# One weight-quantization unit after each of three query blocks instead of three after each head

## The diff under test

In the attention loop the three units that followed each head's last query block become one unit after each of the query blocks 1, 2 and 3. The number of units and their order stay as they are, as do the three units at the start of each group's Q part and the four at the end.

```diff
@@ -705,9 +705,9 @@
                     out=o_sp[h, :, qb * 512:(qb + 1) * 512], in_=ot_b[qpar][:]),
                     f"osp{hq % 2}"))
                 hq += 1
-            for _ in range(3):
-                wq_emit_load(1)
-                wq_emit_quant(1)
+                if qb >= 1:
+                    wq_emit_load(1)
+                    wq_emit_quant(1)
         q_proj_last[grp] = last_qproj[0]
```

## The computation

```python
def attn(X, Wq, bq, Wk, bk, Wv, bv, Wo, bo):        # B=8, S=2048, D=2048, 16 heads of 128
    Q = (X @ Wq.T + bq).reshape(B, S, H, d_head) * scale
    K = (X @ Wk.T + bk).reshape(B, S, H, d_head) * scale
    V = (X @ Wv.T + bv).reshape(B, S, H, d_head)
    scores = einsum('bqhd,bkhd->bhqk', Q, K)         # causal
    attn = softmax(where(tril, scores, -inf))
    return einsum('bhqk,bkhd->bqhd', attn, V).reshape(B, S, D) @ Wo.T + bo

def weight_quant(w):                                 # ternary weights
    s = clip(mean(abs(w)), EPS, None)
    return clip(round(w / s), -1.0, 1.0) * s

def ffn(h, w_up, w_down):                            # w_up 4096x2048, w_down 2048x4096
    h = square(relu(act_quant(h) @ weight_quant(w_up).T))
    return act_quant(h) @ weight_quant(w_down).T

x = x + layernorm(attn(layernorm(x), ...))
x = x + layernorm(ffn(layernorm(x), w_up, w_down))
```

## Where the time went without the edit

| | before |
|---|---|
| median of 3 runs | 6112.64 us (6101.88 to 6118.26) |
| the profiled execution's own time | 6086.32 us |
| its span, slowest core (all cores) | 6084.7 us (6005.4 to 6084.7) |
| TensorE (PE) matmul busy | 2886.9 us, 47% |
| VectorE (DVE) busy | 1890.3 us, 31% |
| ScalarE (ACT) busy | 824.1 us, 14% |
| granted TensorE clock, mean | 0.770 |
| chain of waits, by engine | PE 38%, DVE 17%, DMA 16%, ACT 12% |

### One profiled run, no edit

How to read it: one execution, slowest core, us unless ns; L and a number is a source line. 1 busy time by engine, 2 the same in 40 slices (tenths; PEclk the granted TensorE clock), 3 DMA queues, 4 the chain that set the end, 5 groups by cost and what they waited for, 6 DMA issues and landing times.

```text
span 6084.7 us, 34301 instructions; the slowest of 8 cores (6005.4 to 6084.7 us)
## 1 busy us (share of the span) xinstructions
PE 2886.9 (47%) x10388; PEld 1094.1 (18%) x10388; DVE 1890.3 (31%) x2752; ACT 824.1 (14%) x929; POOL 380.3 (6%) x716
## 2 busy tenths in 40 slices
PE   0000455443744445643437444426847746575376
PEld 0000121111311112211113111102313312232132
DVE  1145031111131211222121321123456365363663
ACT  1100001111001112011110012110011112111110
POOL 0001110000110000100001100010000000000000
PEclk9999966666856667777678677757868878887788
DMA  5677420011120111201111111212134344533443
GB/s 93 99 226 230 98 55 26 34 35 36 33 53 35 35 35 34 49 28 41 35 35 38 45 35 35 83 69 107 49 104 114 111 138 105 161 108 97 127 114 120
DMA packets 358600, 472.12 MB, mean 78 GB/s; under 512 B 161553, under 2 KB 317201, under 8 KB 337681
## 3 DMA queue, kind: packets, MB, share of 16 engines
q0 software_dynamic: 69136, 251.74, 14.7%
q1 hardware_dynamic: 289282, 218.19, 13.4%
HBM read 385.92 MB, written 83.89 MB: 77 GB/s over the span
## 4 chain that ended last, share of the span: by engine, by line
PE 38%; DVE 17%; DMA 16%; ACT 12%; issue 6%; DVEq 4%; SPq 3%; POOL 3%; ACTq 0%; POOLq 0%
PE psB L1045 6%; ACT pt L645 6%; PE psB L473 4%; PE psB L435 4%; PE psB L1171 4%; PE psB L559 4%; DMA xt<-x 3%; DMA wqch<-wdnt 3%; DMA wqch<-wupt 3%; PE psB L789 3%; PE psB L666 3%; DVE tq_bf L387 2%; DMA qfm_ar<-qtile 2%; PE psB L505 2%; PE psA L632 2%
## 5 line engine op out<-in xcount | busy, mean ns | idle before, releaser
L1045 PE MATMUL psB<-wsl_f,qfm_ar 128*128 128x512 bf16 x2048 | 473.4, 396 | 358.4 <-DMA qfm_ar<-qtile 358.4
L1171 PE MATMUL psB<-wsl_f,qfm_ar 128*128 128x512 bf16 x2048 | 496.8, 408 | 265.9 <-DMA qfm_ar<-qtile 218.2
L645 ACT ACTIVATE pt<-psA,negC 128x1024 bf16<-128x1024 f32 x320 | 356.6, 1114 | 722.1 <-PE psA L636 719.9
L666 PE MATMUL psB<-pt,ones_bf 128*128 128x512 bf16 x320 | 152.3, 476 | 587.8 <-DVEq L91 326.9
L655 DVE TENSOR_TENSOR pt<-pt,strip 128x512 bf16<-128x512 bf16 x256 | 97.4, 422 | 1011.8 <-ACT pt L645 1011.8
L585 PE MATMUL psB<-sq_t,ones_f 128*128 128x512 f32 x128 | 86.5, 763 | 569.0 <-DVEq L91 569.0
L559 PE MATMUL psB<-y_fm,wsl 128*128 128x512 bf16 x1024 | 282.0, 438 | 134.3 <-DVEq L91 134.3
L1045 PEld LDWEIGHTS psB<-wsl_f,qfm_ar 128*128 128x128 bf16 x2048 | 205.9, 101 | 625.9 <-issue 404.7
L435 PE MATMUL psB<-y_fm,wsl 128*128 128x512 bf16 x1024 | 229.5, 388 | 179.0 <-DVEq L91 124.0
L1171 PEld LDWEIGHTS psB<-wsl_f,qfm_ar 128*128 128x128 bf16 x2048 | 210.4, 104 | 552.3 <-issue 346.5
L789 PE MATMUL psB<-wo_bf,y_fm 128*128 128x512 bf16 x1024 | 272.6, 434 | 61.2 <-DVEq L91 55.0
(11 more groups left out here) (159 smaller groups left out, 3223.1 us busy)
## 6 DMA issues: line engine op xcount, KB each, us to landing
wsl_f<-tup_sp SPq DMA_DIRECT2D x512, 128.0 KB, 2.7
wsl_f<-tdn_sp SPq DMA_DIRECT2D x512, 128.0 KB, 2.8
wch<-wupt POOLq DMA_DIRECT2D x16, 2048.0 KB, 8.7
wch<-wdnt POOLq DMA_DIRECT2D x32, 1024.0 KB, 5.6
wqch<-wupt POOLq DMA_DIRECT2D x32, 1024.0 KB, 5.7
wqch<-wdnt POOLq DMA_DIRECT2D x32, 1024.0 KB, 5.8
xt<-x SPq DMA_DIRECT2D x16, 1024.0 KB, 12.4
tup_sp<-tq_bf POOLq DMA_DIRECT2D x128, 128.0 KB, 2.2
```

The lines of the kernel that those rows point to most:

```text
L645: exp_done[(hq, u)] = p.op("scalar", lambda e, sb=sb: e.activation(out=p_t[sb][:], in_=S2[sb][:, 0:1024], func=ACT.Exp, bias=negC[:], scal ...
L666: p.op("tensor", lambda e, sb=sb, u=u: e.matmul(PS[5][:, :], ones_bf[:, :], p_t[sb][:, 0:512], start=(u == 0), stop=False))
L1045: t_mm = p.op("tensor", lambda e, par=par, c=c, t=t, j=j: e.matmul(PS[par][:, :], q1fm[:, c * 512 + t * 128: c * 512 + (t + 1) * 128], wsl ...
L1171: t_mm = p.op("tensor", lambda e, par=par, c=c, t=t, s=s: e.matmul(PS[par][:, :], q2fm[:, c * 512 + t * 128: c * 512 + (t + 1) * 128], wsl ...
```

## On the chip

Run time went down by 7.2%.

| | before | after |
|---|---|---|
| median of 10 runs each | 6121.38 us | 5672.1 us |
| ratio of the runs, 95% interval | | 0.9276 (0.924 to 0.9311) |
| profiled execution, slowest core's span | 6084.7 us (core 3) | 5702.4 us (core 1) |
| TensorE / VectorE busy | 2886.9 / 1890.3 us | 2938.5 / 1890.0 us |
| granted TensorE clock, mean of core 3 / core 1 | 0.770 | 0.782 |

The time fell by 7.2%: 6121.38 x (1 - 0.9276) = 443 us, and by the interval 422 to 465 us. The ratio and its interval are of the fast runs alone; two of the ten after, in which one die ran at a lower granted clock, count in the median only. VectorE does the same work as before; only its place in the order has changed.

A forecast was written before the change was run, and what follows sets the result against it. The prediction took VectorE's weight units at each head's end to bound the kernel: 6113 us less 431 us gives 5682 us, plus some 8 us for late loads gives 5690 us, range 5630 to 5735 us.

The forecast's parts named there:

- What bounds the head's end: At a head's end: three weight units in VectorE's program order hold back next Q chunk's evacuation; TensorE idles 39.06 us.
- That the moved units fit: Behind query blocks 1 and 2: a 13.47 us unit fits VectorE's idle 17.90, 19.74 or 14.12 us before first masks.
- The sum: At 16 head ends, group ends and stage's end included, 26.9 us each leave the path: 431 us, giving 5682 us.
- The 8 us that the prediction took back for late loads: In attention's shortest gaps under a microsecond is left, so some 8 us are added back: 5690 us.
- The clock: TensorE after shorter pauses may return at higher rate (16 matmuls 3.62, not 5.75 us): few tens of us either way.
- The other side: In attention, moved units run past the gaps, 32 stay exposed, each new pause costs 2.13 us: 6181 us; slower chance 0.01.

## Review

### Why the prediction was right

The forecast was 5690 us, within 5630 to 5735; measured were 5672.1 us. The main cause of the gain is that two of the three weight units that stood on VectorE between a head's last query block and the next head's Q evacuation now run in stretches of attention in which TensorE and ScalarE need nothing from VectorE. On one and the same core TensorE's waits for this fell by 427.5 us and its span by 432.1 us.

- **What bounds the head's end.** The prediction put it to VectorE's program order: three units, each about 8.5 us of waiting for a load and 5 us of work, hold back the evacuation of a Q chunk that is already multiplied. That held. The idle time there fell from 39.06 to 11.27 us at a head's end. Two sides were tested. With one unit moved instead of two, the gain was 212 us (one run), half. With the units left in place and the loads issued one unit ahead, 24.72 us of idle remained and the kernel took 5782.25 us, a ratio of 0.9479: the load's latency is a good part of a unit's length, but the next unit then waits for the stores of the one before. In the profile of the kernel after, a load of 1 MB landed 5.6 us after its issue (median) and a store of 128 KB after 2.2 us. The Trainium skill's page "DMA: Bandwidth & Descriptors", section "Anatomy of one DMA — SWDGE (gpsimd) path", gives a fixed 2.0 us plus bytes over 436 GB/s; that makes an estimate of 2.3 us for the store, which the trace agrees with (2.2 us), and 4.4 us for the load, which took longer here (5.6 us).
- **That the moved units fit.** The prediction compared 13.47 us for a unit with idle stretches of 14 to 20 us before the first masks. They fit whole: TensorE's wait for masks stayed at 326 us, and the smallest slack left before a block's first mask was 1.94 us on the slowest core. A unit right behind an evacuation is even shorter than the 13.47 us between two units of a burst, because GpSimd doesn't issue four stores (2.13 us) ahead of its load: VectorE waited 6.9 us for it and not 8.6, and was done some 12.5 us after the evacuation began. That place matters and not only the count was shown by two units behind query block 1 and none behind block 2: the second ran past the first mask, the wait for masks grew by 162.5 us on one core, and the kernel took 5850.69 us, a ratio of 0.9602, with the same one unit left at the head's end.
- **The sum.** 16 head ends x 26.9 us = 431 us were forecast. The trace of one core gives 427.5 us (12 head ends inside a group 320.8 us, three group ends 81.0 us, the stage's end 25.7 us), those of all eight 426.1 to 445.4 us. The 8 us that the prediction took back for late loads were not needed, since no unit ran into a mask.
- **The clock.** A few tens of microseconds either way were allowed for TensorE's clock after shorter pauses. No common shift shows: from before to after, attention's matmuls changed by -35.0 to +18.8 us from core to core and by +3.2 us in the mean of the eight, and the Q projections' matmuls took 272.5 us before and 272.1 us after on core 5. The measured gain of 443 us (422 to 465) agrees with the traced 426.1 to 445.4 us of waits, so no further cause is needed.
- **The other side.** The way to a slower kernel was that the moved units would run past the stretches and stay exposed. The mechanism is real, as the two units behind block 1 show, but one unit per block doesn't set it off.

### What to carry to other kernels

An engine with a low busy share can still hold the path, where a burst of side work stands in its program order ahead of something that another engine waits for. Look for the stretches in which nobody needs that engine, measure them from its last duty to its next, and give each one no more side work than fits, waits for loads included: here a unit of 12.5 us went into a stretch of 14.8 us for nothing, and two units, 26 us, in the same place cost about 10 us each time. Ahead of query block 1 the stretch was 9.2 to 10.5 us in the kernel before (core 3), less than a unit takes; the change puts none there. Issuing loads ahead shortens such work but also uncovers the next wait, here that for a single result buffer's stores.

### What the hardware showed besides

In the profiled execution of the kernel after, cores 0 and 1 ran K and V projections slower than all others. On core 1 they took 257.6 + 265.4 us of matmul time, where before it was 230.2 + 229.4 us: 63.4 us more. This is why its span fell by only 361.4 us (6063.8 to 5702.4) though its waits fell by 426.1 us, and why the slowest core's page shows more TensorE work than before. It began in the first K projection, ahead of any unit that the change moves. Two stretches of that projection on core 1 and on core 5 (each row: window, its length, busy time and count of PE, PEld, DVE, ACT and POOL, granted clock, DMA share, GB/s):

```profile
676.00:735.00 59.00, 58.29 (x215) 23.87 (x216) 0.00 (x0) 10.11 (x13) 0.00 (x0) 0.83 0.00 1
...
690.00:730.00 40.00, 40.00 (x154) 16.62 (x153) 0.00 (x0) 7.62 (x10) 0.00 (x0) 0.81 0.00 1
...
```

```profile
676.00:735.00 59.00, 57.41 (x256) 25.48 (x256) 0.00 (x0) 12.43 (x16) 0.94 (x2) 1.00 0.00 1
...
690.00:730.00 40.00, 40.00 (x187) 18.17 (x186) 0.00 (x0) 8.55 (x11) 0.00 (x0) 1.00 0.00 1
...
```

Both cores had waited some 56 us for the weights and then multiplied without a pause. Core 5 was granted a mean of 1.00, the 2.4 GHz level, and did 187 matmuls in the 40 us from 690 us on; core 1 did 154. Core 1's granted clock stood at 0.81 in every slice of 5 us from 685 to 745 us: no mixture of the two levels 1.00 and 0.50 (1.2 GHz), but a steady value between them. In the same execution cores 2 and 3 stood at 0.81 in parts of the output projection and the FFN; in the execution of the kernel before no core did so in two neighbouring slices of 5 us. The same work after the same wait was granted different clocks, and what decides it is not shown here.
